# Attention layer, per-edge phase: three transposed blocks a tile, directions multiplied in after the value projection, destination rows by a 64-node span

### Which function is being tuned?

```python
    msg_s = (s_n @ Ws_src)[src] + (s_n @ Ws_dst)[dst]
    msg_v = einsum('ncx,cd->ndx', v_n, Wv_src)[src] + einsum('ncx,cd->ndx', v_n, Wv_dst)[dst]
    y0, y1 = (rsh[:, 0], rsh[:, 1:4])
    w1 = rbf @ W_rbf
    # _cg_tp: 64 scalars s and 32 vectors v of three components
    #   out_s = [w_ss * s * y0, w_vv0 * (v . y1) / sqrt(3)]                       96 scalars
    #   out_v = [(w_sv * s) * y1, w_vs * v * y0, w_vv1 * cross(v, y1) / sqrt(2)]   64 + 32 + 32 vectors
    m1_s, m1_v = _cg_tp(msg_s, msg_v, y0, y1, w1[:, :64], w1[:, 64:128], w1[:, 128:160], w1[:, 160:192], w1[:, 192:])
    a = (m1_s @ W_alpha).reshape(e, H, 16); a = where(a > 0, a, 0.2 * a); a = sum(a * alpha_dot, -1)
    alpha = softmax of a over the edges of each dst
    val_s = m1_s @ Ws_val                              # 96 -> 64
    val_v = einsum('ecx,cd->edx', m1_v, Wv_val)        # 128 -> 32, for each component x
    val_v = val_v * sigmoid(val_s @ Wg)[..., None]
    ...
```

### Which lines change?

Per tile, three blocks of 128 columns instead of five (four of them transposed) hold the features: scalars; unspread 64 columns beside component 0; components 1 and 2. The value projection maps the unspread columns once, into spare PSUM columns of the transposes; ScalarE copies the result to `rest`, and VectorE multiplies it by the three direction components and adds it to the projected vectors. The one-hot mask of destinations is no longer found by VectorE, transposed and copied: GpSimd compares a row of destinations, loaded onto 64 partitions, with a column of 64 node numbers, and the 64 destination rows come by a plain DMA from the chunk's first node. The mask of the softmax (`m.miss`) is made once for all tiles ahead of the phase.

```diff
@@ attention_tiles_phase
+                link(red(chunk_low[:], by_chunk(span[:, 0:TILES]), AX.X, ALU.max))
+                link(red(chunk_high[:], by_chunk(span[:, TILES:2 * TILES]), AX.X, ALU.max))
...
+                ts(m.chunk_base[:], chunk_low[:], fits[:, 0:1], -1.0, ALU.mult, ALU.mult)
@@ attention_window_phase
+                link(tt(m.miss[:], m.iota[:, 0:TW].unsqueeze(1).to_broadcast([P, TILES, TW]),
+                        rel[:].unsqueeze(2).to_broadcast([P, TILES, TW]), ALU.not_equal))
+                ts(m.miss[:], m.miss[:], -2 * BIG, None, ALU.mult)
+                ts(m.chunk_nodes[:], m.chunk_base[:], m.rows[:, 4:5], None, ALU.add).then_inc(s["made"], 1)
+                nc.vector.tensor_copy(m.chunk_first[:], m.chunk_base[0:1, :]).then_inc(s["made"], 1)
@@ attention_edge_phase, sync
+                def load_row(c, b):
+                    sp.dma_start(dst_row[b][:], io["dst_rows"][bass.ds(c, 1), :].to_broadcast([SPAN, TPC * P])
+                                 ).then_inc(row_loaded[b], 16)
+                def load_window(c, b):
+                    first = sp.value_load(m.chunk_first[0:1, bass.ds(c, 1)], min_val=0, max_val=NP - SPAN)
+                    sp.dma_start(dst_win[b][:], m.dst_ext[bass.ds(first, SPAN), :]).then_inc(win_loaded[b], 16)
@@ gpsimd
-                    nc.gpsimd.indirect_dma_start(
-                        out=dst_win[b][0:WS, :], out_offset=None, in_=m.dst_ext,
-                        in_offset=IndirectOffsetOnAxis(ap=win_col[b][:], axis=0)).then_inc(gathered[b], 16)
...
+                def select(c, use, b, b2):
...
+                    nc.gpsimd.tensor_scalar(onehotT[b2][:], dst_row[b][:], column[b][:, 0:1], None,
+                                            ALU.is_equal).then_inc(s["spans_ready"], 1)
@@ scalar
-                    nc.scalar.copy(onehotT[b2][0:WS, :], p_turn[buf][0:WS, :]).then_inc(s["turned_copied"], 1)
...
-                    nc.scalar.copy(xT[b2][:], p_turn[buf][:]).then_inc(s["turned_copied"], 1)
+                    nc.scalar.copy(xT[b2][:], p_turn[b2][:, 0:XW]).then_inc(s["turned_copied"], 1)
 
                 def values(c, b2):
                     act.wait_ge(s["values_psum"], (c + 1) * TPC + 2)
+                    for half in range(2):
+                        nc.scalar.copy(rest[b2][:].rearrange("p (h k) v -> p k h v", k=2)[:, half],
+                                       p_turn[half][:, XW:XW + 2 * V].rearrange("p (h v) -> p h v", v=V)
+                                       ).then_inc(s["rest_ready"], 1)
@@ vector
-                def find(c, b8):
...
-                def spread(b8, b2):
-                    tt(xs[b2][:, :, 0:3, 0:S], xs[b2][:, :, 4, 0:S].unsqueeze(2).to_broadcast([P, TPC, 3, S]),
-                       y_of(b8)[:, :, 1:4].unsqueeze(3).to_broadcast([P, TPC, 3, S]), ALU.mult)
@@ vector, body
                     dve.wait_ge(s["gated"], c + 1)
                     n0 = link.add(ts(zz[:, :, 0:V], zz[:, :, 0:V], 0.5, 0.5, ALU.mult, ALU.add))
-                    n3 = link.add(ts(miss[:], block_of(j % 8), 1.0, 2 * BIG, ALU.subtract, ALU.mult))
...
+                    dve.wait_ge(s["rest_ready"], c * 2 + 2)
+                    tt(spread_v[b2][:].rearrange("p t (d c) -> p t d c", d=3),
+                       rest[b2][:].unsqueeze(2).to_broadcast([P, TPC, 3, V]),
+                       y[:, :, 1:4].unsqueeze(3).to_broadcast([P, TPC, 3, V]), ALU.mult).then_inc(s["spread_ready"], 1)
+                    dve.wait_ge(s["spread_ready"], c + 1)
+                    tt(zz[:, :, 96:192], p_val[:, :, D:256], spread_v[b2][:], ALU.add).then_inc(s["v_added"], 1)
...
+                    tt(zz[:, :, 96:192].rearrange("p t (d c) -> p t d c", d=3),
+                       zz[:, :, 96:192].rearrange("p t (d c) -> p t d c", d=3),
+                       zz[:, :, 0:V].unsqueeze(2).to_broadcast([P, TPC, 3, V]), ALU.mult).then_inc(s["z_ready"], 1)
...
                     if left >= 2:
                         k2 = crossed(y2, b2)
-                        link.wait(k1)
-                        spread(y2, b2)
-                    if left >= 4:
-                        find(c + 4, (j + 4) % 8)
@@ tensor
-                def turn_onehot(k, c, b8, buf):
...
-                    for j in range(4):
-                        last = turn(p_turn[buf][:, j * P:(j + 1) * P], xs[b2][:, t, j, :], m.ident[:])
+                    for j in range(3):
+                        last = turn(p_turn[t % 2][:, j * P:(j + 1) * P], xs[b2][:, t, j * P:(j + 1) * P], m.ident[:])
...
-                    mm(p_val[:, t, 0:D], xt[:, 3 * P:4 * P], m.att[:], start=True, stop=True)
-                    for d in range(3):
-                        last = mm(p_val[:, t, D + d * V:D + (d + 1) * V], xt[:, d * P:(d + 1) * P], m.val_v[:],
-                                  start=True, stop=True)
+                    mm(p_val[:, t, 0:D], xt[:, 0:P], m.att[:], start=True, stop=True)
+                    mm(p_turn[t % 2][:, at:at + V], xt[0:S, P:2 * P], m.val_v[0:S, :], start=True, stop=True)
+                    mm(p_val[:, t, D:D + V], xt[S:P, P:2 * P], m.val_v[S:P, :], start=True, stop=True)
+                    mm(p_val[:, t, D + V:D + 3 * V], xt[:, 2 * P:3 * P], m.val_c[:], start=True, stop=True
+                       ).then_inc(s["values_psum"], 1)
@@ tensor, body
+                        pe.wait_ge(s["rest_ready"], c * 2 + 2)
...
-                        pe.wait_ge(s["z_ready"], c + 1)
-                        values(k, 0)
+                        pe.wait_ge(s["v_added"], c + 1 + 2)
+                        values(T, 0)
...
-                    if left >= 4:
-                        turn_onehot(k + 4, c + 4, (j + 4) % 8, buf[4])
```

More of the change, by code:

```diff
@@ L69, in setup_phase @@
     s = names(m, "loaded stored rounds_made ends_ready spans_ready linked")
[L70 to L126, removed]
@@ new lines, in setup_phase, with _ @@
+    with ExitStack() as ctx:
+        m.ends, m.span = [ctx.enter_context(nc.sbuf_tensor(name, [P, 2 * CH], F32)) for name in ("ends", "span")]
+        with nc.Block() as block:
+            @block.sync
+            def _(sp):
+                loads = [(m.dst_i[:], io["dst"]), (m.y[:], io["y"]), (m.ident[:], io["ident"]), (m.iota[:], io["iota"]),
+                         (m.lane[:], io["lane"]),
+                         (m.rows[:], io["rows"]), (m.x[:], io["x"].rearrange("(p t) f -> p t f", t=NT)),
+                         (m.attr[:], io["attr"]), (m.src[:], io["src"])]
+                for to, what in loads:
+                    sp.dma_start(to, what).then_inc(s["loaded"], 16)
+                sp.wait_ge(s["loaded"], 16 * len(loads))
+                sp.wait_ge(s["rounds_made"], 2)
+                sp.dma_start(m.rounds_dram, m.rounds_i[:]).then_inc(s["stored"], 16)
+                sp.dma_start(m.group_rounds_dram, m.group_rounds_i[:]).then_inc(s["stored"], 16)
+                sp.wait_ge(s["stored"], 32)
+            @block.gpsimd
+            def _(pool):
+                pool.wait_ge(s["ends_ready"], 2)
+                nc.gpsimd.partition_all_reduce(m.span[:], m.ends[:], P, RMAX).then_inc(s["spans_ready"], 1)
+            @block.vector
+            def _(dve):
+                link = linker(dve, s["linked"])
+                nc.vector.memset(m.zero[:], 0.0)
+                nc.vector.memset(m.eps[:], EPS)
+                nc.vector.memset(m.rel[:], -1.0)
+                nc.vector.memset(m.group_rows[:], 0)
+                dve.wait_ge(s["loaded"], 16 * 9)
+                link(nc.vector.tensor_copy(m.dst_f[:], m.dst_i[:]))
+                by_chunk = m.dst_f[:].rearrange("p (c t) -> p c t", t=TPC)
+                nc.vector.tensor_reduce(m.ends[:, 0:CH], by_chunk, AX.X, ALU.min, negate=True).then_inc(s["ends_ready"], 1)
+                nc.vector.tensor_reduce(m.ends[:, CH:2 * CH], by_chunk, AX.X, ALU.max).then_inc(s["ends_ready"], 1)
+                dve.wait_ge(s["ends_ready"], 2)
+                nc.vector.scalar_tensor_tensor(
+                    m.dst_f[:].unsqueeze(2), m.y[:, 0:CH * TPC * NY].rearrange("p (n k) -> p n k", k=NY)[:, :, NY - 1:NY],
+                    1e4, m.dst_f[:].unsqueeze(2), ALU.mult, ALU.add).then_inc(s["ends_ready"], 1)
+                dve.wait_ge(s["ends_ready"], 3)
+                nc.vector.tensor_scalar(m.dst_f[:], m.dst_f[:], -1e4, None, ALU.add)
+                dve.wait_ge(s["spans_ready"], 1)
+                link(nc.vector.tensor_tensor(m.ends[:, 0:CH], m.span[:, 0:CH], m.span[:, CH:2 * CH], ALU.add))
+                link(nc.vector.tensor_reduce(m.fits[:], m.ends[:, 0:CH], AX.X, ALU.max))
+                link(nc.vector.tensor_scalar(m.fits[:], m.fits[:], float(W - 1), None, ALU.is_le))
+                nc.vector.tensor_scalar(m.base0[:], m.span[:, 0:CH], m.fits[:, 0:1], -1.0, ALU.mult, ALU.mult)
+                nc.vector.tensor_scalar(m.rounds_i[:], m.fits[0:1, :], float(1 - ROUNDS), float(ROUNDS),
+                                        ALU.mult, ALU.add).then_inc(s["rounds_made"], 1)
```

(83 more changed lines are left out.)

185 lines of the change are left out of this document (81 added, 104 removed).

### Where does the old version spend its time?

How to read it: one execution, slowest core, us unless ns; L and a number is a source line. 1 busy time by engine, 2 the same in 40 slices (tenths; PEclk the granted TensorE clock), 3 DMA queues, 4 the chain that set the end, 5 groups by cost and what they waited for, 6 DMA issues and landing times. The chain is left out here.

```text
span 7573.7 us, 125303 instructions
## 1 busy us (share of the span) xinstructions
PE 6109.1 (81%) x32954; PEld 4584.7 (61%) x32954; DVE 4990.6 (66%) x10973; ACT 2867.6 (38%) x8147; POOL 4577.8 (60%) x3689
## 2 busy tenths in 40 slices
PE   3999999999994967999998799999755555555697
PEld 1888888888883863555556455555534444444586
DVE  4899899999995446666664666666444444444698
ACT  1555555656550433434442344444211111111233
POOL 1444444444436214777773477777338888888886
PEclk8899999999995988999997899999766666666799
DMA  3233333333322862333332233333256666666200
GB/s 131 75 81 82 82 80 83 84 84 81 82 76 75 226 187 74 68 68 68 68 68 59 77 71 71 70 71 71 59 154 90 89 89 89 88 90 89 39 17 21
DMA packets 528611, 629.86 MB, mean 83 GB/s; under 512 B 143218, under 2 KB 424666, under 8 KB 518786
## 3 DMA queue, kind: packets, MB, share of 16 engines
q0 software_dynamic: 256368, 324.06, 24.4%
q1 hardware_dynamic: 272018, 303.48, 13.0%
HBM read 411.13 MB, written 216.07 MB: 83 GB/s over the span
## 5 line engine op out<-in xcount | busy, mean ns | idle before, releaser
L285 POOL DMA_INDIRECT L_e_xj<-table,L_e_src_cols x1568 | 1595.9, 1018 | 576.3 <-issue 437.2
L948 POOL DMA_INDIRECT by_src<-L_e_message,L_e_index x784 | 1230.7, 1570 | 337.9 <-DMA by_src<-L_e_message,L_e_index 138.4
L386 PE MATMUL L_e_acc<-L_e_feat,L_e_onehot 128*128 128x384 f32 x3136 | 1221.2, 537 | 95.8 <-DVE L_e_feat L347 91.8
L386 PEld LDWEIGHTS L_e_acc<-L_e_feat,L_e_onehot 128*128 128x128 f32 x3136 | 610.4, 205 | 546.8 <-issue 266.6
L1012 PE MATMUL L_e_mixed<-L_e_same,L_e_weighted 128*120 128x128 f32 x1568 | 388.0, 426 | 684.8 <-DVE L_e_weighted L985 684.8
L1608 POOL DMA_INDIRECT L_ae_xj<-src_ext,L_ae_src_cols x784 | 781.7, 997 | 240.9 <-issue 240.2
L1012 PEld LDWEIGHTS L_e_mixed<-L_e_same,L_e_weighted 128*120 128x120 f32 x1568 | 328.8, 304 | 755.2 <-DVE L_e_weighted L985 755.2
L1604 POOL DMA_INDIRECT L_ae_dst_win<-dst_ext,L_ae_win x196 | 207.6, 1059 | 869.9 <-DMA L_ae_scal<-in_a 778.9
L363 PEld LDWEIGHTS L_e_wgt<-L_cl_fc,L_e_hidden 64*128 64x128 f32 x3136 | 502.4, 188 | 322.0 <-issue 318.8
L1933 PEld LDWEIGHTS L_ae_ps_val<-L_al_val_v,L_ae_xT 128*128 128x128 f32 x4704 | 633.7, 199 | 0.0
L363 PE MATMUL L_e_wgt<-L_cl_fc,L_e_hidden 64*128 64x192 f32 x3136 | 618.8, 338 | 0.0
(11 more groups left out here) (358 smaller groups left out, 14034.3 us busy)
## 6 DMA issues: line engine op xcount, KB each, us to landing
slots<-L_ae_stage SPq DMA_DIRECT2D x196, 320.0 KB, 3.2
L_ag_raw<-slots SPq DMA_DIRECT2D x49, 1280.0 KB
L_e_src_row<-in_src_rows SPq DMA_DIRECT2D x196, 256.0 KB, 3.6
L_e_xj<-table,L_e_src_cols POOLq DMA_INDIRECT x1568
L_e_window<-sums SPq DMA_DIRECT2D x196, 75.0 KB, 2.1
L_ae_xj<-src_ext,L_ae_src_cols POOLq DMA_INDIRECT x784
by_src<-L_e_message,L_e_index POOLq DMA_INDIRECT x784, 3.4
sums<-L_ut_tables SPq DMA_DIRECT2D x5, 2000.0 KB, 19.0
```

The source lines that it names most:

```text
L285: nc.gpsimd.indirect_dma_start(out=xj[b][:, t, :], out_offset=None, in_=table, in_offset=IndirectOffsetOnAxis(ap=src_cols[b][:, t:t + 1], ...
L386: mm = nc.tensor.matmul(acc[b2][:, 0:4 * MID], onehot[j % 2][:, t, :], feat[j % 2][:, t, :, :].rearrange("p k c -> p (k c)"), start=(j % G ...
L948: nc.gpsimd.indirect_dma_start(out=m.by_src[t], out_offset=IndirectOffsetOnAxis(ap=index[b][:, t:t + 1], axis=0), in_=message[b][:, t, :], ...
```

### What were the times without the change?

| | before |
|---|---|
| median of 3 runs (lowest to highest) | 7590.45 us (7581.91 to 7595.97) |
| profiled execution: time, span | 7575.51 us, 7573.7 us |
| busy over the span | PE 81%, DVE 66%, ACT 38%, POOL 60% |
| 1200 to 2200 us, in the per-edge phase: busy us of 1000 | PE 945.09, PEld 828.12, DVE 919.24, ACT 603.60, POOL 476.51 |
| the same: granted clock | 0.97 |
| transposes of features (L1925), whole phase | x3136, 482.4 us busy |
| transposes of one-hot masks (L1897), 600 to 1600 us | x380, 58.0 us busy |
| value projections (L1933), whole phase | x4704, 612.2 us busy |

### Faster or slower?

New time over old: 1.048, so slower.

| | before | after |
|---|---|---|
| median (lowest to highest), 4 runs each | 7586.18 us (7574.08 to 7595.97) | 7950.49 us (7911.49 to 7966.17) |
| ratio, 95% interval | | 1.048 (1.0441 to 1.0519) |
| profiled span | 7573.7 us | 7909.7 us |

The change makes the kernel slower, by 4.8%. The profiled spans differ by 336 us, the medians by 364; what follows divides up the 336. To place them I take the start of VectorE's maximum over the turned mask, one in each of the 196 bodies. The first comes at 204.6 us before and 227.8 us after (+23); from first to last it is 2062 and 2365 us (+302); behind the last it is 5307 and 5317 us (+10). So 302 of 336 us lie in the running bodies.

What follows compares the result with a forecast made beforehand. The prediction took VectorE alone to bound the body, about 9.65 us. From 7590 us it took 50 for VectorE's wait and 25 at a lowered clock, and added 18 ahead of the phase: 7533 us, range 7455 to 7625.

Steps and rivals of the forecast that it cites:

- The comparison fits beside four gathers: On GpSimd: the new comparison, about 1.2 us a chunk, fits beside four gathers in a body of 9.65 us.
- The body becomes VectorE's alone, 9.65 us: In the running body: VectorE alone sets its length, so its 0.29 us wait goes in some 170 chunks, gaining 50 us.
- VectorE's work would stay as it was: On VectorE in a body: what goes (0.95 us spread, two mask operations) and two 384-column operations that come net to zero.
- TensorE is relieved by about 1.2 of 9.6 us, perhaps more from shorter projections.: On TensorE per chunk: four feature and four mask transposes go, about 1.2 of 9.6 us, perhaps more from shorter projections.
- 25 us where a lowered clock stretches a body.: In bodies that TensorE at a lowered clock stretches: perhaps 25 us gained.
- Returns stay: At the loop's returns: VectorE's idle time of 2.51 us on issue stays as before.
- 18 us ahead of the phase: Ahead of the phase: two operations over 6272 columns, 9 us each at most, cost about 18 us.
- The named way to the other side: In the body: comparison or longer projection-to-gate chain holds VectorE up 0.6 us, 118 us back, about 7650 us; slower 0.21.

### Why was the prediction wrong?

The prediction was 7533 us (7455 to 7625), faster with a chance of 0.67; measured were 7950 us, 4.8% slower.

**The main cause.** GpSimd's new comparison stands behind the four gathers of its chunk and so runs just when VectorE makes the last product that TensorE's transposes wait for. It holds VectorE up (a product of 128 columns takes 0.69 us where it overlaps a comparison and 0.28 us where it doesn't), TensorE gets a pause of some 0.6 us for the features beside the one of 1.10 us for the sum, and the granted clock falls again and again: 110 of 195 bodies run below full clock, against 33 before. With the comparison moved ahead of the gathers, and nothing else changed, the ratio to the kernel before is 1.002 instead of 1.048. In profiled spans the 336 us split by two runs: that one 7587 us, 13 more than before; the changed kernel with TensorE's pause filled by useless matmuls, which has the comparison's hold but the full clock, 7681 us, 94 more; the changed kernel itself 7910 us, 229 more. So 229 us are clock, 94 us the hold, 13 us the rest. The first is an upper bound, as the filled kernel's body at full clock is also 0.13 us shorter; counted by bodies, the 110 below full clock take 208 us more than as many at full clock. The clock's part goes back to the comparison too: with it moved ahead of the gathers only 11 bodies are below full clock.

**"The comparison fits beside four gathers" on GpSimd: the step that failed.** It counted only GpSimd's own time. That was too small too (1.6 to 2.3 us, not 1.2), but GpSimd has room even so. What counted was the neighbour: VectorE's product of 128 columns goes from 0.28 us to a median of 0.69, and the gate's scaling beside it from 0.22 to 0.57 us. The Trainium skill, page "SBUF — State Buffer", section "Who interferes with whom", says that a VectorE instruction with two SBUF inputs contends with a GpSimd instruction that reads SBUF, and that the second to issue blocks. The product of two SBUF tiles agrees in kind (0.28 to 0.69 us); a difference of two SBUF tiles that ran inside a comparison of 1.57 us with the comparison moved up took 0.55 us as before, which does not agree, and the measurement decides.

**"The body becomes VectorE's alone, 9.65 us": failed too.** It measured 11.04 us at full clock (median). I summed VectorE's work and left out the loop of waits. In the changed kernel a body is VectorE's way from the attention product to the sum that TensorE's next projection waits for, plus TensorE's way from there to the back transpose that the next attention product waits for: 5.29 us (1205.94 to 1211.23) and 5.52 us (to 1216.75), together 10.81. With only 64 columns compared it is 4.82 and 5.52 us. Before, neither wait was there (the projection waited 0.31 us for ScalarE's copy, VectorE 0.29 us for the transposed mask), but the body can be cut at the same two instructions: 4.27 us (1211.04 to 1215.31) and 5.67 us (to 1220.98).

```profile
1211.04 0.68 DVE L1876 TENSOR_TENSOR L_ae_attended<-L_ae_ps_last,L_ae_ycol 128x512 f32<-128x512 f32 x1
...
1214.76 0.55 DVE L1846 TENSOR_TENSOR L_ae_z<-L_ae_z,L_ae_ps_val 128x384 f32<-128x384 f32 x1
...
1220.98 0.68 DVE L1876 TENSOR_TENSOR L_ae_attended<-L_ae_ps_last,L_ae_ycol 128x512 f32<-128x512 f32 x1
```

So the product and sum now ahead of the projection add 0.55 us, the comparison 0.47 us, and the rest of the way is 0.15 us shorter. That VectorE's work would stay as it was came out about right; where it stands did not: with the spread gone VectorE waits 0.48 us at the end of that stretch, and the work that came lies between two projections.

**"TensorE is relieved by about 1.2 of 9.6 us, perhaps more from shorter projections."** At full clock a body's TensorE time falls from 9.64 us to a median of 9.41 (mostly 9.2 to 9.6). The transposes went as said, but a tile's projection grew from 0.86 to 0.98 us (start of it to the start of the next transposes: 1217.18 to 1218.04 before, 1212.98 to 1213.96 after).

**"25 us where a lowered clock stretches a body."** The sign was wrong. I took less work on TensorE as a gain at a lowered clock. (The sum behind it was off by little: 95 bodies of 9.94 us and 12 returns of 2.5 us are 974 us, which leaves 26 us of 1000 and not 30.) Before, 33 of 195 bodies lie below full clock, 32 of them at the loop's returns; after, it is 110, spread over the loop: TensorE pauses about 0.6 and 1.10 us in a full-clock body, and a later body then runs at 0.58. Either pause filled or gone is enough. Four matmuls of 64 columns in the second pause left 3 of 195, a clock of 0.98 and some 230 us less; the moved comparison took the first pause away, kept the second at 1.10 us, and left 11. The Trainium skill, page "TensorE: Matmul & The Clock Gate", section "Part 1: The HAM clock gate", says that the gate follows how busy the array has lately been. The trace agrees in this: with TensorE busy for a median of 10.05 us of a full-clock body instead of 9.41, by useless work, the granted clock of 200 to 1200 us rose from 0.86 to 0.98.

**"Returns stay", the 2.5 us of issue at each return of the loop.** They did not: the returns of the loop, 22 with some 2.5 us of issue each before, cost nothing after. The packets of the instruction queue went down with them, first before, then after:

```profile
q14 instruction: 167, 1.37, 0.1%
```

```profile
q14 instruction: 59, 0.48, 0.0%
```

The issue time alone was some 57 us. But a lowered clock came with it: the 44 bodies at the 22 returns took 558 us before, 120 more than as many bodies of 9.95 us. Without this the moved comparison, with a body of 10.32 us, would not end level with a kernel whose body is 9.95.

**"18 us ahead of the phase", for the new work done once.** The first body comes 23 us later, about as said. Another 10 us come behind the last body, where I had put nothing.

**The named way to the other side** was the right one, this comparison or the longer chain holding VectorE up by 0.6 us a body; both did, 0.87 us together in the body above and 1.09 us in the medians at full clock. Its price, 118 us back and 7650 us, had the body too short and left out the clock, which was some two thirds of the loss. It deserved more than the chance of 0.21: of all steps it was the one that I had no row for.

### What carries over to other kernels?

Before giving an idle engine an elementwise instruction, look up which instructions of the neighbour it will run beside, and whether another engine waits for them; moving it within its own engine's order can be worth more than its length. In a pipeline of two engines that hand work back and forth, add up the way around the loop, not each engine's work: work taken from outside it gains nothing, and work put into it costs in full. Where TensorE stops being the bound, look at the pauses it gets: one of 1.10 us a body did little to the clock here, and a second one of some 0.6 us beside it cost more by the clock than by its length.

### What did the runs show of the hardware that I had not expected?

- A GpSimd comparison of 64 x 512 and a VectorE product of 128 x 512 that start within 0.1 us of each other delay one of the two: 1.60 us beside 1.16 (0.69 alone), or 2.13 us beside 0.69. In the changed kernel a comparison that starts 0.8 us ahead of the product of 128 columns took 2.24 us and the product 0.69 (0.28 alone), so both can grow. Beside the attention product, which reads PSUM, and the two instructions behind it, the comparison took 1.57 us and delayed nothing.
- Useless matmuls in a pause of 1.1 us raised the granted clock of 200 to 1200 us from 0.86 to 0.98 and took some 230 us off the kernel.
- The loop with 11 linked VectorE instructions a body returned without the 2.5 us of issue that the one before, with 13, showed, and so did the one with 12 and the five blocks put back; the kernel before with a comparison added kept its 13 and the 2.5 us. The instruction queue had 58 or 59 packets where returns cost nothing and 167 where they did. Which engine's instructions had been too many wasn't tried.
